# First two pairs of x in one transfer, and moved steps in the engines' orders, in a graph-network kernel on eight cores

### What does this kernel compute?

```python
def _gcn_layer(x, adj, W, b):
    return einsum('bnm,bmh->bnh', adj, einsum('bnf,fh->bnh', x, W)) + b

def reference(x, adj, nodemask, W1, b1, W2, b2, W3, b3, Wqk, Wv):      # x (64,128,256), adj (64,128,128)
    h = maximum(layernorm(x), 0)
    g = relu(_gcn_layer(h, adj, W1, b1))
    g = relu(_gcn_layer(g, adj, W2, b2))
    x = x + _gcn_layer(g, adj, W3, b3)
    h = maximum(layernorm(x), 0)
    q, k = split(h @ Wqk, 2, axis=-1)
    v = h @ Wv
    agg = einsum('bij,bjd->bid', adj, k * mask[:, :, None])
    w = (1 / sqrt(256)) * mask * einsum('bid,bid->bi', q, agg)
    return x + softmax(w, axis=1)[:, :, None] * v
```

### Which lines change?

The host gives x of pairs 0 and 1 as one array with 4096 bytes for each partition, and one DMA brings it into one tile; the two pairs become views of that tile and share one semaphore. Pairs 2 and 3 are loaded as before. SyncE so has one issue fewer ahead of all other loads. The orders of the four compute engines are written anew: among others, TensorE takes zT of pairs 2 and 3 before o2 of pairs 0 and 1, VectorE takes w_hi of w1 before aT_hi of pair 0 and the statistics of pair 2 before zT_lo of pair 1, ScalarE takes zT_hi of pair 2 right behind h of pair 2, and near the end one more v product stands between turn_w:1 and turn_p:1.

```diff
@@ -35,30 +35,30 @@
 
 STORE_ORDER = (0, 1, 2)
 SP_ORDER = """
-x:0 x:1 first:0 weight:w1 adj:1 weight:w2 x:2 adj:2 weight:w3 x:3 adj:3 qk:0 qk:1 b3:0 weight:wv
+x01:0 first:0 weight:w1 adj:1 weight:w2 x:2 adj:2 weight:w3 x:3 adj:3 qk:0 qk:1 b3:0 weight:wv
 """
 PE_ORDER = """
-warm:13 zT:0/0 zT:1/1 o1:0/2 o1:1/3 s2:0/4 s2:1/5 o2:0/6 zT:2/7 o2:1/0 o1:2/1 m:0/2 s3:0/3 s2:2/4 zT:3/5 x1:0/6 s3:1/7
-o1:3/0 m:1 o2:2/1 x1:1/3 s2:3/4 s3:2/5 h2T:0/6 o2:3/7 x1:2/0 t:0/1 s3:3/3 h2T:1/2 agg:0/4 x1:3/5 v:0/6 v:1/7 h2T:2/0
-agg:1/3 t:1/4 t:2/5 h2T:3/2 turn_w:0/1 agg:2/3 agg:3/0 t:3/4 turn_p:0/3 v:2/2 v:3/1 turn_w:1/0 v:4/5 v:5/3 turn_p:1/6
-v:6/4 v:7/7
+warm:13 zT:0/0 zT:1/1 o1:0/2 o1:1/3 s2:0/4 s2:1/5 zT:2/6 o2:0/7 o1:2/0 o2:1/1 zT:3/2 m:0/3 s3:0/4 s2:2/5 s3:1/6 x1:0/7
+o1:3/0 o2:2/1 m:1 x1:1/4 s2:3/2 s3:2/5 h2T:0/6 o2:3/7 x1:2/0 t:0/1 s3:3/4 h2T:1/3 agg:0/2 x1:3/5 agg:1/6 v:0/7 h2T:2/0
+t:1/4 t:2/2 h2T:3/3 agg:2/5 turn_w:0/6 agg:3/1 t:3/0 v:1/4 turn_p:0/5 v:2/3 turn_w:1/6 v:3/1 v:4/2 v:5/0 turn_p:1/5
+v:6/7 v:7/4
 """
 ACT_ORDER = """
-h:0 h:1 zT_hi:0 zT_hi:1 o1:0 o1:1 s2:0 h:2 s2:1 o2:0 zT_hi:2 o2:1 o1:2 h:3 s3_hi:0 zT_hi:3 s2:2 s3_hi:1 o1:3 o2:2 h2:0
-m_hi:0 h2m_hi:0 s2:3 s3_hi:2 h2T_hi:0 o2:3 h2:1 h2m_hi:1 s3_hi:3 h2T_hi:1 agg:0 h2:2 h2T_hi:2 h2m_hi:2 agg:1 h2:3
+h:0 h:1 zT_hi:0 zT_hi:1 o1:0 o1:1 s2:0 h:2 zT_hi:2 s2:1 o2:0 h:3 zT_hi:3 o1:2 o2:1 s3_hi:0 s2:2 s3_hi:1 o1:3 o2:2 h2:0
+m_hi:0 h2m_hi:0 s2:3 s3_hi:2 h2T_hi:0 o2:3 h2:1 h2m_hi:1 s3_hi:3 h2T_hi:1 agg:0 h2:2 h2m_hi:2 agg:1 h2T_hi:2 h2:3
 h2m_hi:3 h2T_hi:3 agg:2 exp:0 agg:3 p_col:0 scale_v:0 exp:1 p_col:1
 """
 DVE_ORDER = """
-stats1:0 aggr1:0 stats1:1 aggr1:1 shift1:0 shift1:1 aT_hi:0 w_hi:w1 w_lo:w1 zT_lo:0 aT_hi:1 w_hi:w2 zT_lo:1 stats1:2
-w_hi:w3 o1_hi:0 aggr1:2 o1_lo:0 aT_hi:2 o1_hi:1 shift1:2 o1_lo:1 stats1:3 aggr1:3 zT_lo:2 o2_hi:0 shift1:3 o1_hi:2
-o2_hi:1 o1_lo:2 s3_lo:0 aT_hi:3 zT_lo:3 w_hi:wv x1:0 s3_lo:1 stats2:0 aggr2:0 o1_hi:3 o1_lo:3 shift2:0 o2_hi:2 x1:1
-m_lo:0 stats2:1 aggr2:1 s3_lo:2 h2T_lo:0 shift2:1 o2_hi:3 x1:2 stats2:2 aggr2:2 h2m_lo:0 shift2:2 s3_lo:3 h2m_lo:1
-x1:3 h2T_lo:1 stats2:3 aggr2:3 weigh:0 shift2:3 h2T_lo:2 weigh:1 h2m_lo:2 h2m_lo:3 least:0 h2T_lo:3 inverse:0 weigh:2
-weigh:3 least:1 inverse:1 out:1 out:2 out:3
+stats1:0 aggr1:0 stats1:1 aggr1:1 shift1:0 shift1:1 w_hi:w1 aT_hi:0 w_lo:w1 zT_lo:0 w_hi:w2 aT_hi:1 stats1:2 zT_lo:1
+aggr1:2 o1_hi:0 o1_lo:0 shift1:2 aT_hi:2 o1_hi:1 o1_lo:1 w_hi:w3 stats1:3 aggr1:3 w_hi:wv zT_lo:2 shift1:3 o2_hi:0
+o1_hi:2 o1_lo:2 o2_hi:1 s3_lo:0 zT_lo:3 aT_hi:3 s3_lo:1 x1:0 stats2:0 o1_hi:3 aggr2:0 o1_lo:3 o2_hi:2 shift2:0 x1:1
+stats2:1 m_lo:0 aggr2:1 h2m_lo:0 s3_lo:2 h2T_lo:0 shift2:1 o2_hi:3 x1:2 stats2:2 aggr2:2 h2m_lo:1 shift2:2 s3_lo:3
+h2T_lo:1 x1:3 stats2:3 aggr2:3 weigh:0 shift2:3 h2T_lo:2 weigh:1 h2m_lo:2 h2m_lo:3 least:0 h2T_lo:3 weigh:2 inverse:0
+weigh:3 least:1 out:1 inverse:1 out:2 out:3
 """
 POOL_ORDER = """
-pow1:0 pow1:1 aT_lo:0 w_lo:w2 pow1:2 add_b3:0 pow1:3 w_lo:w3 o2_lo:0 minus_mask:0 o2_lo:1 aT_lo:1 add_b3:1 aT_lo:2
-w_lo:wv add_b3:2 pow2:0 o2_lo:2 aT_lo:3 add_b3:3 pow2:1 o2_lo:3 pow2:2 pow2:3 add_v:0
+pow1:0 pow1:1 w_lo:w2 minus_mask:0 pow1:2 w_lo:w3 pow1:3 w_lo:wv o2_lo:0 add_b3:0 aT_lo:0 o2_lo:1 add_b3:1 aT_lo:1
+aT_lo:2 aT_lo:3 pow2:0 o2_lo:2 add_b3:2 pow2:1 add_b3:3 o2_lo:3 pow2:2 pow2:3 add_v:0
 """
 
 
@@ -80,8 +80,8 @@
     return banks
 
 
-def gnn_kernel(nc, x, first_in, adjT, qkT, weights, b3, out):
-    PAIRS, N, _, F = x.shape
+def gnn_kernel(nc, x01, x, first_in, adjT, qkT, weights, b3, out):
+    PAIRS, N, _, F = out.shape
     assert N == P and F == 2 * P
     C = F // P
     B = PAIRS * GB
@@ -117,7 +117,8 @@
         lo = {k: sb(f"{k}_lo", [P, C, F], F32R) for k in WEIGHTS + ("m",)}
 
 
-        x_pair = per_pair("x_pair", [P, GB, F])
+        x_first = sb("x_first", [P, 2, GB, F])
+        x_pair = [x_first[:, 0], x_first[:, 1]] + [sb(f"x_pair{p}", [P, GB, F]) for p in range(2, PAIRS)]
         aT = [first[:, 0:GB * P].rearrange("p (g n) -> p g n", g=GB)] + [sb(f"aT{p}", [P, GB, P]) for p in range(1, PAIRS)]
         aT_hi = per_pair("aT_hi", [P, GB, P], F32R)
         aT_lo = per_pair("aT_lo", [P, GB, P], F32R)
@@ -166,7 +167,8 @@
             return psum[:, bank["turn_p", q], 0:rows[q]]
 
 
-        x_loaded = sems("x_loaded", range(PAIRS))
+        x_first_loaded = sem("x_first_loaded")
+        x_loaded = {0: x_first_loaded, 1: x_first_loaded, **sems("x_loaded", range(2, PAIRS))}
         adj_loaded = sems("adj_loaded", range(PAIRS))
         qk_loaded = sems("qk_loaded", range(C))
         weight_loaded = sems("weight_loaded", WEIGHTS)
@@ -208,8 +210,11 @@
 
         @block.sync
         def _(sp):
+            def load_x01(_):
+                sp.dma_start(x_first[:], x01).then_inc(x_first_loaded, 16)
+
             def load_x(p):
-                sp.dma_start(x_pair[p][:], x[p]).then_inc(x_loaded[p], 16)
+                sp.dma_start(x_pair[p][:], x[p - 2]).then_inc(x_loaded[p], 16)
 
             def load_first(_):
                 sp.dma_start(first[:], first_in).then_inc(adj_loaded[0], 16)
@@ -226,7 +231,7 @@
             def load_b3(_):
                 sp.dma_start(b3_all[:], b3.partition_broadcast(P)).then_inc(b3_loaded, 16)
 
-            load = {"x": load_x, "first": load_first, "adj": load_adj, "qk": load_qk, "weight": load_weight, "b3": load_b3}
+            load = {"x01": load_x01, "x": load_x, "first": load_first, "adj": load_adj, "qk": load_qk, "weight": load_weight, "b3": load_b3}
             for what, at in steps_of(SP_ORDER):
                 load[what](at)
 
@@ -713,13 +718,14 @@
     per_core = []
     for graphs, adjs, masks in zip(*(np.split(np.asarray(a), CORES) for a in (x, adj, nodemask))):
         adjT = by_pair(adjs.transpose(0, 2, 1))
-        per_core.append({"in_x": by_pair(graphs), "in_adjT": adjT[1:],
+        pairs = by_pair(graphs)
+        per_core.append({"in_x01": np.ascontiguousarray(pairs[0:2].transpose(1, 0, 2, 3)), "in_x": pairs[2:], "in_adjT": adjT[1:],
                          "in_first": np.ascontiguousarray(np.concatenate([adjT[0].reshape(P, -1), masks.T] + bias_cols, axis=1)), **shared})
 
     nc = bacc.Bacc("TRN2", target_bir_lowering=False, num_devices=1)
     dram = {name: nc.dram_tensor(name, a.shape, F32, kind="ExternalInput").ap() for name, a in per_core[0].items()}
-    result = nc.dram_tensor("out_0", per_core[0]["in_x"].shape, F32, kind="ExternalOutput").ap()
-    gnn_kernel(nc, dram["in_x"], dram["in_first"], dram["in_adjT"], dram["in_qkT"], {k: dram[f"in_{k}"] for k in WEIGHTS},
+    result = nc.dram_tensor("out_0", (len(graphs) // GB, P, GB, graphs.shape[2]), F32, kind="ExternalOutput").ap()
+    gnn_kernel(nc, dram["in_x01"], dram["in_x"], dram["in_first"], dram["in_adjT"], dram["in_qkT"], {k: dram[f"in_{k}"] for k in WEIGHTS},
                dram["in_b3"], result)
     r = run_bass_kernel_spmd(nc, per_core, core_ids=list(range(CORES)))
     return np.concatenate([core["out_0"].transpose(0, 2, 1, 3).reshape(-1, *x.shape[1:]) for core in r.results])
```

### What did one profiled run look like?

One profiled execution on the slowest core, in us unless ns is written; L12 is line 12 of the kernel. 1 busy time (PEld: TensorE's weight loads), 2 busy tenths in 40 slices (PEclk: granted clock), 3 DMA queues, 4 the chain that ended last, 5 costly groups with the idle time before them and its releaser, 6 DMA issues.

```text
span 58.2 us, 1125 instructions; the slowest of 8 cores (57.1 to 58.2 us)
## 1 busy us (share of the span) xinstructions
PE 52.9 (91%) x395; PEld 47.9 (82%) x395; DVE 39.6 (68%) x123; ACT 33.0 (57%) x70; POOL 25.9 (45%) x32
## 2 busy tenths in 40 slices
PE   1999875999999999999999999999999999999910
PEld 0333255998999999999999999999999999899900
DVE  2058279499930708629696698897999897926940
ACT  5300961455498766342457998958939979243100
POOL 4005450715598094997983898472004000053000
PEclk9999999999999999999999999999999999999999
DMA  0696999989300000000000000000000000000584
GB/s 0 206 261 117 259 283 300 316 186 223 109 0 11 0 0 0 0 0 0 6 0 0 11 0 6 0 0 0 0 0 0 0 0 0 11 0 6 224 342 149
DMA packets 2885, 4.40 MB, mean 76 GB/s; under 512 B 320, under 2 KB 1216, under 8 KB 2880
## 3 DMA queue, kind: packets, MB, share of 16 engines
q1 hardware_dynamic: 2880, 4.33, 26.6%
HBM read 3.28 MB, written 1.05 MB: 74 GB/s over the span
## 4 chain that ended last, share of the span: by engine, by line
PE 79%; DMA 12%; SPq 3%; DVE 1%; issue 1%
PE psum L530 60%; DMA aT<-in_adjT 12%; PE psum L608 6%; PE psum L561 5%; PE psum L639 3%; PE psum L550 3%; SPq L212 1%; PE psum L683 1%; DVE x_pair L494 1%; SPq L224 1%; SPq L215 1%; PE psum L677 0%
## 5 line engine op out<-in xcount | busy, mean ns | idle before, releaser
L270 POOL TENSOR_TENSOR rstd<-mv,minus_half 128x2 f32<-128x2 f32 x8 | 6.4, 805 | 10.0 <-DVE mv L413 9.9
L304 ACT ACTIVATE h<-x_pair,shift,rstd 128x256 f32<-128x256 f32 x16 | 8.6, 592 | 3.8 <-DVE shift L419 3.8
L286 POOL TENSOR_TENSOR feat_lo<-feat,feat_hi 128x512 fp32r<-128x512 f32 x4 | 5.6, 1388 | 4.6 <-DVE feat_hi L440 4.6
L404 DVE BATCH_NORM_STATS2 stats<-x_pair 128x6 f32<-128x256 f32 x16 | 5.9, 413 | 2.4 <-DMA x_pair<-in_x 2.4
L542 PE MATMUL psum<-zeros 128*128 128x512 bf16 x13 | 5.7, 632 | 1.2 <-DVE zeros L380 1.2
L428 DVE TENSOR_TENSOR feat_lo<-psum,feat_hi 128x512 fp32r<-128x512 f32 x4 | 2.8, 690 | 4.4 <-ACT feat_hi L313 4.4
L530 PE MATMUL psum<-w_hi,feat_hi 128*128 128x256 f32 x32 | 5.4, 291 | 0.1
L277 POOL TENSOR_TENSOR x_pair<-x_pair,b_all 128x512 f32<-128x512 f32 x4 | 5.2, 1298 | 0.6 <-DMA b_all<-in_b 0.6
L542 PEld LDWEIGHTS psum<-zeros 128*128 128x128 bf16 x13 | 1.8, 145 | 4.2 <-issue 3.0
L530 PE MATMUL psum<-w_hi,feat_lo 128*128 128x256 f32 x32 | 5.1, 283 | 0.0
L530 PE MATMUL psum<-w_lo,feat_hi 128*128 128x256 f32 x32 | 5.1, 283 | 0.0
(11 more groups left out here) (83 smaller groups left out, 145.3 us busy)
## 6 DMA issues: line engine op xcount, KB each, us to landing
x_pair<-in_x SPq DMA_DIRECT2D x4, 256.0 KB, 5.1
w_raw<-in_w SPq DMA_DIRECT2D x3, 256.0 KB, 7.0
out<-x_pair SPq DMA_DIRECT2D x3, 256.0 KB, 2.1
qk<-in_qkT SPq DMA_DIRECT2D x2, 256.0 KB, 7.7
aT<-in_adjT SPq DMA_DIRECT2D x3, 128.0 KB, 7.1
wv_raw<-in_wv SPq DMA_DIRECT2D x1, 256.0 KB, 7.6
out<-x_pair SPq DMA_DIRECT2D x2, 128.0 KB, 1.8
first<-in_first SPq DMA_DIRECT2D x1, 134.0 KB, 5.4
```

The lines of the kernel that those rows point to most:

```text
L270: pool.tensor_tensor(rstd[p][:], mv[p][:, :, 1], minus_half[:], ALU.pow).then_inc(rstd_made[layer], 1)
L286: pool.tensor_tensor(feat_lo[p][:], feat[p][:], feat_hi[p][:].bitcast(F32), ALU.subtract).then_inc(o2_lo_made, 1)
L304: nc.scalar.activation(dst[p][:, g], x_pair[p][:, g], ACT.Relu, bias=shift[p][:, g:g + 1], scale=rstd[p][:, g:g + 1]).then_inc(made, 1)
L404: last = nc.vector.bn_stats(stats[p][:, g, 0:6], x_pair[p][:, g, :])
```

### How long did it take before?

| | |
|---|---|
| time, median of 3 runs | 59.5 us (59.24 to 59.56) |
| profiled execution, its own time | 59.96 us |
| span, slowest core (core 2) | 58.2 us |
| spans of the other cores | 57.1 to 57.4 us |
| mean granted TensorE clock | 0.993 to 1.000 of full speed |
| PE busy | 52.9 us, 91% of the span |
| DVE, ACT, POOL busy | 39.6, 33.0, 25.9 us |
| start of the product zT of pair 1, cores 0 to 7 | 8.15, 7.98, 9.43, 8.30, 8.45, 8.16, 8.19, 7.72 us |

### Faster or slower?

Change in run time: +4.2%.

| | before | after |
|---|---|---|
| time, median of 6 executions each | 59.37 us | 63.07 us |
| spans by core, profiled execution | 57.1 to 58.2 us | 59.1 to 60.4 us |
| PE busy, slowest core | 52.9 us | 53.4 us |
| statistics of pair 0 begin, cores 0 to 7 | 3.31, 3.97, 3.60, 3.65, 3.43, 3.81, 4.25, 3.51 us | 5.49, 4.85, 4.88, 4.68, 4.58, 5.33, 4.84, 5.22 us |
| zT of pair 1 begins, cores 0 to 7 | 8.15, 7.98, 9.43, 8.30, 8.45, 8.16, 8.19, 7.72 us | 9.44, 8.80, 8.82, 8.62, 8.53, 9.28, 9.56, 9.17 us |

The kernel became slower: ratio 1.0422, 95% interval 1.0307 to 1.0538. The ratio compares only executions within 1.5% of the shortest of their kernel, which leaves out one of 65.33 us before and four of 62.83 to 63.98 us after; what sets those four apart, a lowered clock on single cores, is itself a part of the effect, as will be seen.

What follows compares the result with a forecast made beforehand. It took TensorE (91% busy) as the limit; seven cores start even or a little later, the late adjacency block comes 0.4 to 0.8 us earlier, summing to -0.2 us: 59.3 us, range 58.8 to 60.0.

Steps and rivals of the forecast that it cites:

- TensorE sets the end: From the first product needing the second pair, TensorE runs almost gapless to the end, 91% busy, about 0.3 us of pauses.
- one issue fewer brings the second adjacency block earlier: Start on core 2, the slowest: one issue fewer ahead moves the block, whose product began at 9.43 us, up about 0.43 us.
- the second pair's product comes 4.0 us after both pairs have landed: Start: h 2.21 us after the first statistics, first product 0.74 later, second pair's product 1.0 after that.
- The landing of the joint transfer: Start: x of pairs 0 and 1 lands at 4.1 to 4.4 us on most cores, 4.6 on the latest.
- the strongest way to a loss: Start: joint transfer lands at 5.3 us, second product starts at 9.3, time about 60.1 us; slower given chance 0.30 overall.
- further on should neither fill nor open much: After the start: the new order should barely change TensorE's pauses, about 0.3 us, so only the start counts.

### Why was the prediction wrong?

I predicted 59.3 us, a small gain, by way of a start that would come no later on most cores and earlier on the latest one. The kernel took 63.07 us. The main cause is the joint transfer: it lands late on some cores, and the wait for it is long enough that TensorE's clock halves there; with nothing but the transfer changed the kernel took 63.86 us. A second, separate cause is a stall of 1.1 us from two moved steps of VectorE; with nothing but the orders changed it took 60.75 us.

- **That TensorE sets the end, so that a later start makes a later end,** held. The product of the second pair started later and everything behind it slid: it began at 8.2 us (median of the cores) before and at 8.8 us after on the cores with a full clock.
- **That one issue fewer brings the second adjacency block earlier** held so far that in the profile of the changed kernel no core waits for it any more; before, the slowest core did, until 9.43 us. It gained nothing, because h had become the later of the two.
- **That the second pair's product comes 4.0 us after both pairs have landed** held on the cores with a full clock: core 0 landed by 5.49 us and began the product at 9.44. On the one with a halved clock it was 4.7 (4.84 to 9.56).
- **The landing of the joint transfer is the term that was mis-sized.** I put it at 4.1 to 4.4 us, 4.6 on the latest core, by taking it between the landing of pair 0 and that of pair 1. It measured 4.58 to 5.49 us. With the transfer alone joined and all old orders it was 3.99 to 6.83 us, and the kernel took 63.9 us against 59.4. Two further runs say what it is. Two transfers with a wait for both took 59.7 us, with statistics at 3.99 to 4.87 us; one issue in 2048-byte pieces took 64.0 us. So neither the waiting for both pairs (0.4 us) nor the size of the pieces is the cause, but the single issue. With all later loads held back on every core until it had landed, it landed by 4.18 to 4.85 us; so the later loads, which now come 0.4 us sooner, delay it beyond 5 us. My argument counted the earlier issue of these loads as a pure gain. It also took the landing as one value for most cores. In all 24 pairs of neighbouring cores (0 and 1, 2 and 3, 4 and 5, 6 and 7) in the six profiled executions with a joint transfer, the core whose first bytes moved later was also the one that landed later, by 0.2 to 2.8 us. Whether the neighbour's traffic or the core's own makes it late, and why two issues suffer less beside the same loads, was not tested. I had named a landing at 5.3 us as the strongest way to a loss, at 60.1 us. That landing came, on two cores; its price was too low because it held neither the clock nor the stall.
- **The clock was left out of the sum.** I had the later start cost only its own length. But TensorE's 13 matmuls on zeros ended at 5.6 to 6.9 us, and with h late it idled 0.9 to 2.7 us. On one core of the profiled execution the granted clock fell to 0.50 (1.2 GHz) after 2.04 us of idling and stayed for about 3.4 us; its two first products took 3.65 us instead of 2.11. Over six executions 11 of 48 core spans show it, none of 184 of the kernel before, and these cores set the time of five executions. With 19 matmuls on zeros instead of 13, 0 of 32 core spans show it and the time fell from 63.07 to 61.75 us. Over all nine kernels profiled, 11 of the 13 cores that idled 2.00 us or longer ahead of the first product lost the clock, and none of the 59 that idled less. The Trainium skill, "TensorE: Matmul & The Clock Gate", section "What's actually happening", says that the array's clock is 1.2 GHz by default and that activity releases it, and that the monitor runs free of the kernel, so that the point of change varies. The trace agrees with that: another core idled 2.65 us and kept the full clock, while the one with 2.04 us lost it.
- **That the order moves "further on should neither fill nor open much" was false.** With the new orders alone, both transfers as before, the kernel took 60.75 us, 1.4 us more (ratio 1.0246), with no lowered clock at all. I had judged the orders by TensorE's row, where the products are only permuted, and not by what stands in front of each step on the other engines. VectorE's aggregate of pair 0 moved behind a step that waits for ScalarE (0.64 us later by it), and its shift behind the step that releases a long GpSimd subtraction, beside which the shift took 1.24 us instead of 0.15; h2 of pair 0 began at 32.58 us instead of 30.46 on one core (0.7 us of it from the later start), and ScalarE, in order, then came late with s2 of pair 3, for which TensorE waited 1.1 us on every core. With just those two steps moved back the wait was gone, and an execution of the changed kernel with no lowered clock took 60.24 us instead of 61.42.

The sum after the fact, for a core with a full clock: on core 3 the second pair's product began 0.3 us late (8.30 to 8.62), the first product of s2 0.6 us late (12.44 to 13.06), and the stall adds 1.4 (the wait of 1.1 us, and 1.16 us instead of 0.89 for the block of products behind it). That makes 2.0, and its span grew from 57.2 to 59.2. The rest is the clock: the one execution without a lowered clock took 61.42 us, the median 63.07. The parts don't add up plainly: the transfer alone lost 4.5 us and the orders alone 1.4, but together they lost 3.7. With the transfer alone the profiled landings were later (to 6.83 us) although the list of loads is the same, and TensorE had small waits of 0.2 to 0.5 us for VectorE near the start that the new orders do not have; how much each of these two contributes was not measured.

### What carries over to other kernels?

Before an order is changed, walk each in-order engine and ask of every moved step what the step now in front of it waits for; a cheap step that feeds another engine must not stand behind a wait, nor behind the step that starts a long GpSimd operation beside it. A start that comes later costs more than its own length where TensorE then idles: look at the gap between the last warm-up matmul and the first product, and size the warm-up for the latest core, not the median. Judge a transfer by when the last of it lands on the slowest core with all its neighbours in flight, and read many executions of all cores, since a single profile can show one such core or none.

### What did the runs show of the hardware?

- One issue of 512 KB landed at 4.0 to 6.8 us; two of 256 KB, issued 0.4 us apart with the same loads behind them, had both landed by 4.0 to 4.9 us in the run that waited for both, and by 5.3 us on the latest core of the kernel before; 2048 or 4096 bytes in a piece made no difference (64.0 and 63.9 us). With all later loads held back the single issue landed at 4.2 to 4.9 us.
- The single issue treats the two cores of a neighbouring pair unequally: 4.10 to 4.13 us on one core of each pair and 5.72 to 6.71 on the other in one execution. With two issues and a wait for both, the two were at most 0.5 us apart.
- The clock was lost on 11 of 13 cores that idled 2.00 us or longer, the shortest 2.00 us, and kept after 2.25 and 2.65 us; it was never lost after 1.89 us or less (59 cores).
- The granted clock reads 1.00 through the 13 matmuls on zeros on every core of the changed kernel, yet they all begin at 1.18 us and end at 5.56 to 6.91 us: on core 0 the weight loads for them are 0.43 us apart to the end, on core 1 the last five fall within 0.96 us, from 4.09 us on. A reading of 1.00 at the very start is no proof of the full rate.
- The shift, a VectorE step on 128x2 elements, took 0.15 us before and 1.24 us in the changed kernel, where it started at 31.30 us and ended at 32.54. GpSimd's subtraction beside it, core 3 after:

```profile
31.24 1.29 POOL L291 TENSOR_TENSOR feat_lo<-feat,feat_hi 128x512 fp32r<-128x512 f32 x1
```

  It ran to 32.53 us; with the shift moved back ahead of it, the shift took 0.15 us again, on all eight cores. The Trainium skill, "Trainium Architecture — The Big Picture", section "What this means for kernel authors", tells of a port pair that VectorE and GpSimd share under an exclusive lock; the shift's end at GpSimd's end agrees with that.
